# Three small expert tiles moved into the list of tiles, and routing in five batches instead of eight

### What does this kernel compute?

```python
h = einsum('bct,bcd->bdt', x, cond_weights[conditions]).reshape(4096, 256)
scores = sigmoid(h @ gate_w.T)                       # [4096, 32]
sb = scores + gate_bias
# group score: sum of the two largest of each group; the best 2 groups stay
# top 8 of what is left; weights = scores there / their sum * 2.5
lat = h @ fc1_w.T                                    # [4096, 128]
a = square(relu(einsum('tl,eil->eti', lat, w1))) * cw.T[:, :, None]
routed = einsum('eti,eli->tl', a, w2) @ fc2_w.T
shared = square(relu(h @ shared_up_w.T)) @ shared_down_w.T
out = x + (shared + routed)
```

### Which lines change?

The three small tiles stand at places 4, 9 and 14 (counted from 0) of the list of 19. The 16 tiles of 512 rows keep their rule: even places take them from the front of the groups, odd places from the back. The routing goes by batches of 2, 2, 2, 1 and 1 blocks; an instruction that took 128 elements per partition for a block takes 256 for two. In a batch of two blocks POOL waits, before the second block, until all scatters so far have landed. The orders on PE, ACT, DVE and SP are arranged anew around this: the split of the last group's weights moves behind unit 13 of the shared expert, its store behind the padding, and SP reads two table entries instead of four before it loads the first weights.

```diff
-BATCHES = BLOCKS
-NB = BT
+BATCH_BLOCKS = [2, 2, 2, 1, 1]
+BATCHES = len(BATCH_BLOCKS)
+FIRST_BLOCK = [sum(BATCH_BLOCKS[:n]) for n in range(BATCHES + 1)]
+FIRST_TILE = [BT * n for n in FIRST_BLOCK]
+NT = [BT * n for n in BATCH_BLOCKS]
+NB = max(NT)
...
-ROWS_OF = [BT] * BIG_TILES + [BT * (GROUPS - 1 - n) // GROUPS for n in range(SMALL_TILES)]
+SMALL_AT = slice(4, 15, 5)
+SMALL_PLACES = list(range(X_TILES))[SMALL_AT]
+ROWS_OF = [BT * (GROUPS - 1 - SMALL_PLACES.index(n)) // GROUPS if n in SMALL_PLACES else BT for n in range(X_TILES)]
...
 # SP
+            store_shared(0)
+            next_x(0)
             store_split(0)
             load_raw(1)
-            store_shared(0)
-            next_x(0)
...
             store_shared(4)
-            store_split(3)
...
                 sp.dma_start(rows_dram[bass.ds(pad, BANK), :], pad_rows).then_inc(pads_stored, DMA)
-            for i in range(4):
+            store_split(3)
+            for i in range(2):
                 read_table(i)
-            for i in range(2):
                 read_group(i)
...
             load_rows(0)
-            for i in range(1, 3):
+            load_sid(1)
+            load_rows(1)
+            for i in range(2, 4):
+                read_table(i)
                 load_sid(i)
-            load_rows(1)
-            load_sid(3)
 # POOL
-                for n in range(NB):
+                for n in range(FIRST_TILE[k], FIRST_TILE[k + 1]):
+                    if n == FIRST_TILE[k] + BT:
+
+                        pool.wait_ge(rows_scattered, TOP_GROUPS * n * DMA)
                     for which in range(TOP_GROUPS):
...
 # DVE, one of many: the same instruction over NT[k] tiles
-                    step(dve.tensor_tensor(squared[:, :, :], root[:, :, :], root[:, :, :], ALU.mult))
+                    step(dve.tensor_tensor(squared[:, 0:NT[k], :], root[:, 0:NT[k], :], root[:, 0:NT[k], :], ALU.mult))
...
 # DVE, the order at the end of the routing
+            rest(9)
             group_scores(4)
             pick_groups(4)
+            add_shared(4)
+            rest(10)
             read_rank(4)
             slot_of_token(4)
+            largest(4)
+            mark(4)
+            combine_weights(4)
+            rest(11)
+            tile_table()
+            roots(4)
+            rest(12)
+            add_shared(5)
+            rest(13)
             rest_of_weights(3)
-            tile_table()
-            rest(10)
-            rest(11)
-            add_shared(5)
-            rest(12)
-            rest(13)
             add_shared(6)
```

More of the change, by code:

```diff
@@ L1 @@
+import itertools
 from contextlib import ExitStack
@@ L27 @@
 S_RING = 4
-BATCHES = BLOCKS
-NB = BT
+BATCH_BLOCKS = [2, 2, 2, 1, 1]
+BATCHES = len(BATCH_BLOCKS)
+FIRST_BLOCK = [sum(BATCH_BLOCKS[:n]) for n in range(BATCHES + 1)]
+BATCH_OF = [k for k, n in enumerate(BATCH_BLOCKS) for _ in range(n)]
+FIRST_TILE = [BT * n for n in FIRST_BLOCK]
+NT = [BT * n for n in BATCH_BLOCKS]
+NB = max(NT)
 SCORES_RING = 4
@@ L76 @@
 TILE0 = TRI0 + GROUPS * GROUPS
-FIRST0 = TILE0 + BIG_TILES * GROUPS
-REGION0 = FIRST0 + BIG_TILES
+FIRST0 = TILE0 + X_TILES * GROUPS
+REGION0 = FIRST0 + X_TILES
 SMALL0 = REGION0 + GROUPS
@@ L144, in adaln_ffn @@
         before = sb("before", [P, GROUPS, GROUPS])
-        scores = sb("scores", [P, SCORES_RING, NB, EXPERTS])
+        scores = sb("scores", [P, SCORES_RING, BT, EXPERTS])
         biased, work, masked, left = (
             rows_sb[:, n // 2, 2 * (n % 2):2 * (n % 2) + 2, :].rearrange("q j l -> q (j l)")
-            .rearrange("q (n e) -> q n e", e=EXPERTS)[:, 0:NB, :] for n in range(4))
-        cw, clamped, root, squared = (s_t[:, 0, n * NB * EXPERTS:(n + 1) * NB * EXPERTS]
+            .rearrange("q (n e) -> q n e", e=EXPERTS) for n in range(4))
+        cw, clamped, root, squared = (s_t[:, n // 2, (n % 2) * NB * EXPERTS:(n % 2 + 1) * NB * EXPERTS]
                                       .rearrange("q (n e) -> q n e", e=EXPERTS) for n in range(4))
@@ L170, in adaln_ffn @@
         t_skip = sb("t_skip", [1, GROUPS])
-        t_past = sb("t_past", [1, BIG_TILES, GROUPS])
-        t_jump = sb("t_jump", [1, BIG_TILES, GROUPS])
+        t_past = sb("t_past", [1, X_TILES, GROUPS])
+        t_jump = sb("t_jump", [1, X_TILES, GROUPS])
+        t_small_row, t_small_group = (sb(n, [1, SMALL_TILES]) for n in ("t_small_row", "t_small_group"))
         t_rest, t_rank = (sb(n, [1, GROUPS]) for n in ("t_rest", "t_rank"))
@@ L279, in three, with tiles_of @@
             return ((w_hi, v_hi), (w_lo, v_hi), (w_hi, v_lo))
+        def tiles_of(k):
+            return slice(FIRST_TILE[k], FIRST_TILE[k + 1])
         def scatters(k):
-            return (k + 1) * TOP_GROUPS * NB * DMA
+            return FIRST_TILE[k + 1] * TOP_GROUPS * DMA
         @block.sync
@@ L483, in scatter @@
                 pool.wait_ge(ids_ready, k + 1)
[L484 removed]
+                pool.wait_ge(lat_copied, FIRST_BLOCK[k + 1])
                 pool.wait_ge(s_ready, k + 1)
                 pool.wait_ge(idx_ready, k + 1)
[L487 removed]
+                for n in range(FIRST_TILE[k], FIRST_TILE[k + 1]):
+                    if n == FIRST_TILE[k] + BT:
+                        pool.wait_ge(rows_scattered, TOP_GROUPS * n * DMA)
                     for which in range(TOP_GROUPS):
                         pool.indirect_dma_start(
[L490 to L491 removed]
+                            rows_dram, bass.IndirectOffsetOnAxis(ap=slot_idx[:, which, n:n + 1], axis=0),
+                            payload[:, n, :], None).then_inc(rows_scattered, DMA)
             for k in range(BATCHES):
@@ L579, in rank @@
                 ranks[0] += 1
[L580 to L583, removed]
+                n, f = NT[k], FIRST_TILE[k]
+                pe.matmul(rank_ps[:, 0:n, :], tri[:, :], chosen[:, tiles_of(k), :], start=True, stop=False)
+                for d in range(1, n):
+                    last = pe.matmul(rank_ps[:, d:n, :], ones[:, :], chosen[:, f:f + n - d, :], start=False,
+                                     stop=k == 0 and d == n - 1)
                 if k > 0:
-                    last = pe.matmul(rank_ps[:, :, :], ones[:, :],
-                                     so_far[:, k - 1, :].unsqueeze(1).to_broadcast([P, NB, GROUPS]),
+                    last = pe.matmul(rank_ps[:, 0:n, :], ones[:, :],
+                                     so_far[:, k - 1, :].unsqueeze(1).to_broadcast([P, n, GROUPS]),
                                      start=False, stop=True)
@@ L737, in _ @@
             shared_down(4)
-            rank(3)
             shared_up(6)
@@ L743, in _ @@
             project(7)
-            rank(4)
+            rank(2)
             shared_down(6)
@@ L925, in _ @@
             latent_and_scores(7)
+            round_weights(2)
             relu_shared(8)
             square_shared(8)
+            relu_shared(9)
+            square_shared(9)
+            relu_shared(10)
+            square_shared(10)
+            relu_shared(11)
+            square_shared(11)
             round_weights(3)
-            for u in range(9, SHARED_UNITS):
+            for u in range(12, SHARED_UNITS):
                 relu_shared(u)
@@ L1010, in per_group, with over_group, scores_of @@
             def per_group(t):
-                return t[:, :, :].rearrange("q n g -> q (n g)")
-            def over_group(t):
-                return per_group(t).unsqueeze(2).to_broadcast([P, NB * GROUPS, GROUP_SIZE])
+                return t.rearrange("q n g -> q (n g)")
+            def over_group(t, k):
+                return per_group(t).unsqueeze(2).to_broadcast([P, NT[k] * GROUPS, GROUP_SIZE])
+            def scores_of(k):
+                f = FIRST_BLOCK[k] % SCORES_RING
+                return scores[:, f:f + BATCH_BLOCKS[k], :, :].rearrange("q b n e -> q (b n) e")
             def group_scores(k):
@@ L1019, in group_scores @@
                     dve.wait_ge(consts_ready, 2)
-                dve.wait_ge(scores_ready, k + 1)
-                step(dve.tensor_tensor(biased[:, :, :], scores[:, k % SCORES_RING, :, :],
-                                       bias_sb[:, :].unsqueeze(1).to_broadcast([P, NB, EXPERTS]), ALU.add))
+                dve.wait_ge(scores_ready, FIRST_BLOCK[k + 1])
+                step(dve.tensor_tensor(biased[:, 0:NT[k], :], scores_of(k),
+                                       bias_sb[:, :].unsqueeze(1).to_broadcast([P, NT[k], EXPERTS]), ALU.add))
@@ L1027, in group_scores @@
                 steps_done()
-                step(dve.tensor_reduce(per_group(count), grouped(work[:, :, :]), AX.X, ALU.add))
-                step(dve.scalar_tensor_tensor(grouped(left[:, :, :]), grouped(work[:, :, :]), -BIG,
-                                              grouped(biased[:, :, :]), ALU.mult, ALU.add))
+                step(dve.tensor_reduce(per_group(count[:, 0:NT[k], :]), grouped(work[:, 0:NT[k], :]), AX.X, ALU.add))
+                step(dve.scalar_tensor_tensor(grouped(left[:, 0:NT[k], :]), grouped(work[:, 0:NT[k], :]), -BIG,
```

(134 more changed lines are left out.)

102 lines of the change are left out of this document (28 added, 74 removed).

### What does the profiler show before the change?

How to read it: one execution, slowest core, us unless ns; L and a number is a source line. 1 busy time by engine, 2 the same in 40 slices (tenths; PEclk the granted TensorE clock), 3 DMA queues, 4 the chain that set the end, 5 groups by cost and what they waited for, 6 DMA issues and landing times. The chain is left out here.

```text
span 479.2 us, 7187 instructions
## 1 busy us (share of the span) xinstructions
PE 406.5 (85%) x2267; PEld 355.6 (74%) x2267; DVE 326.1 (68%) x709; ACT 253.4 (53%) x330; POOL 187.4 (39%) x156
## 2 busy tenths in 40 slices
PE   8687967888587649598999999999999999999830
PEld 8677957788567649595888888888888888889730
DVE  0369996899996562327878777887877877777300
ACT  1371531623053025517777877778777787777310
POOL 5010605714366720000145554444465544345542
PEclk9998997999698779979999999999999999999655
DMA  5996545155021284987599999998999889997732
GB/s 175 256 294 253 144 168 183 63 188 185 22 98 58 86 288 129 342 255 257 203 195 220 229 220 222 210 232 224 298 372 312 223 225 252 333 322 175 171 43 33
DMA packets 67403, 97.76 MB, mean 204 GB/s; under 512 B 19423, under 2 KB 48214, under 8 KB 66774
## 3 DMA queue, kind: packets, MB, share of 16 engines
q1 hardware_dynamic: 53362, 81.91, 52.2%
q0 software_dynamic: 13296, 15.08, 19.3%
q10 hardware_dynamic: 708, 0.32, 0.3%
HBM read 94.48 MB, written 30.18 MB: 260 GB/s over the span
## 5 line engine op out<-in xcount | busy, mean ns | idle before, releaser
L510 POOL DMA_INDIRECT out_x<-res,sid_sb x70 | 115.7, 1653 | 186.7 <-ACT res L886 85.1
L983 DVE TENSOR_TENSOR act_lo<-act_full,act_hi 128x1024 fp32r<-128x1024 f32 (+3 forms) x92 | 105.7, 1150 | 25.0 <-ACT act_full L852 17.7
L1242 DVE SCALAR_TENSOR_TENSOR scaled<-h_banks,cond_bd 128x1024 f32<-128x1024 f32 (+3 forms) x76 | 86.5, 1138 | 40.2 <-PE h_banks L669 40.1
L669 PE MATMUL h_banks<-xc_hi,w_ring 128*128 128x512 f32 (+3 forms) x304 | 95.3, 396 | 3.1 <-DMA w_ring<-w_dram 0.9
L489 POOL DMA_INDIRECT rows_dram<-payload,slot_idx x64 | 63.1, 986 | 77.0 <-DVE slot_idx L1142 59.7
L690 PE MATMUL y_banks<-act_hi,w_ring 128*128 128x512 f32 (+3 forms) x304 | 79.4, 384 | 1.6 <-ACT act_hi L850 1.6
L850 ACT ACTIVATE act_hi<-scaled 128x1024 fp32r<-128x1024 f32 (+3 forms) x76 | 75.0, 986 | 2.5 <-PE y_banks L690 1.6
L852 ACT ACTIVATE act_full<-scaled 128x1024 f32<-128x1024 f32 (+3 forms) x76 | 74.7, 983 | 0.0
L627 PE MATMUL y_banks<-small_hi,act_hi 128*128 128x256 f32 x128 | 42.5, 332 | 29.8 <-DVE act_lo L983 16.1
L690 PEld LDWEIGHTS y_banks<-act_hi,w_ring 128*128 128x128 f32 x304 | 56.8, 196 | 12.6 <-issue 1.2
L669 PEld LDWEIGHTS h_banks<-xc_hi,w_ring 128*128 128x128 f32 x304 | 52.0, 193 | 14.9 <-issue 5.1
(11 more groups left out here) (147 smaller groups left out, 668.8 us busy)
## 6 DMA issues: line engine op xcount, KB each, us to landing
w_ring<-w_dram SPq DMA_DIRECT2D x76, 512.0 KB
cond_bd<-s_dram SPq DMA_DIRECT2D x64, 512.0 KB, 5.3
w_dram<-w_ring SPq DMA_DIRECT2D x8, 1024.0 KB, 7.1
x_in<-in_x SPq DMA_DIRECT2D x8, 512.0 KB, 7.0
res<-in_experts_raw SPq DMA_DIRECT2D x4, 1024.0 KB, 9.5
out_x<-x_in SPq DMA_DIRECT2D x8, 512.0 KB, 3.2
rows_sb<-rows_dram SPq DMA_DIRECT2D x16, 256.0 KB, 5.0
rows_dram<-in_pad_rows SPq DMA_DIRECT2D x5, 328.0 KB, 3.7
```

The costliest lines, as they stand in the source:

```text
L510: pool.indirect_dma_start(out, bass.IndirectOffsetOnAxis(ap=sid_sb[:, i % SID_RING, j, GROUP_SIZE:PER_GROUP], axis=0), res[:, i % 2, j * H ...
L669: last = pe.matmul(h_banks[:, s, m * BANK:m * BANK + SIZE[i]], w, v, start=n == 0, stop=n == 2)
L983: dve.tensor_tensor(lo, full, hi.bitcast(f32), ALU.subtract).then_inc(act_lo_ready, 1)
L1242: dve.scalar_tensor_tensor(pair(scaled, i, u), h, 0.0, scale, ALU.max, ALU.mult).then_inc(scaled_ready, 1)
```

### What were the times without the change?

| | |
|---|---|
| time, median of 3 runs | 479.07 us (476.79 to 481.1) |
| time of the profiled execution / its span | 481.01 us / 479.2 us |
| busy: PE, DVE, ACT, POOL | 406.5, 326.1, 253.4, 187.4 us |
| first / last scatter of rows issued on POOL | 75.03 us / 170.62 us |
| first matmul of the experts | 212.22 us |
| last matmul | 460.63 us |
| last add to the output issued on POOL | 472.40 us |

### What was predicted before the run?

The prediction took VectorE to bound the kernel between 72 and 180 us. From 479 us it took 13 us for an earlier start of the experts and 1 us net for the new places: 465 us, range 451 to 477.

### What happened to the run time?

Change in run time: -3.6%.

The changed kernel takes 461.06 us (median of 4 runs, 458.83 to 462.87) where the kernel before takes 477.93 us on the same chip (4 runs, 475.76 to 481.1): a ratio of 0.964, with a 95% interval of 0.956 to 0.972. The profiled execution took 462.87 us, its span is 461.1 us.

What follows compares the result with a forecast made beforehand.

Steps and rivals of the forecast that it cites:

- The forecast 22 us: Routing on VectorE: three pairs of blocks, about 7.5 us saved for each, save about 22 us of VectorE time.
- I take 13 us off the start: Start of the experts: 13 us earlier, as the split behind unit 13 gives back some of VectorE's 22 us.
- the fewer table reads: SP's table reads before the experts' first weights: fewer of them win a little, with no size given.
- Net about -1 us: Small tiles spread out: about 10 us of stalls removed, against three more weight loads, a 5 us stall and 4 us.
- about 10 us of stalls removed at the end: End of the kernel: small tiles starve TensorE there; run among full tiles, they remove about 10 us of stalls.
- a stall of 5 us behind the 128-row tile: Behind the 128-row tile: its successor's scales and weights have little time to load, a stall of some 5 us.
- 4 us for a last tile with four adds: End of the list: the last tile has four adds instead of one, which costs some 4 us.

### Why was the prediction right, and where it was not?

The prediction was 465 us (451 to 477), as 479 less 13 us for an earlier start of the experts and 1 us at the end. The kernel took 461.06 us, so direction and size of the sum hold. That the sum came so close is in part luck, since two errors partly cancel: in the profiled executions the experts started 26.7 us earlier, twice what was forecast, and the rest grew by 8.6 us instead of shrinking by 1.

**The main cause is the doubled routing instructions.** The prediction said that VectorE bounds the first stage (its row shows this for 108 to 144 us; from 144 to 180 us VectorE is busy only 20.58 of 36 us), that a routing instruction on 256 elements takes about 0.43 us where two on 128 take 0.59, and that three pairs of blocks save about 22 us of VectorE. The trace has 0.425 us for 256 and 0.294 for 128 elements. With each two-block step run block after block, and the new order, scatters and places kept, the table of tiles was ready 24.8 us later, the experts started 24.3 us later (209.8 instead of 185.5 us), and the kernel took 1.017 times the time of before instead of 0.964. So 24.3 of the 26.7 us of the first stage, and more than the whole gain of the change, hang on the number of short instructions ahead of the table. Of the 24.8 us at the table, 18.3 are busy time of VectorE (326.2 less 307.9 us), for 123 instructions less (705 less 582). The forecast 22 us were counted with 48 instructions less for each pair of blocks, where it is 41, at nearly the price that was measured. The rest is not isolated, but part of it stands between dependent instructions, which start 0.46 us apart at 0.425 us and 0.33 apart at 0.29 (at 98.97 and 99.43 us, and at 120.79 and 121.12 us of the changed kernel).

Of the duration itself, the Trainium skill says the same: in "VectorE: DVE Perf Modes", section "The TRN2 errata — SBUF-src ops pay a fixed extra latency per instruction", a float32 addition of two tensors with N elements per partition takes (N + 151) / 0.96 ns, measured there at N of 512 and 2048. An estimate by that for the multiplications here is 291 and 424 ns for 128 and 256 elements. By that, the trace agrees.

**The step that failed first: "I take 13 us off the start."** The prediction let the split of the last weights, which now stands behind unit 13 of the shared expert, eat some 9 of the 22 us. It does cost something: from the first padding transfer (the table) to the token numbers the way grew from 28.7 to 33.0 us, and TensorE waited 15.24 us instead of 5.00 there. But that is 4.3 us and not 9. And the prediction had no term for the new order, which brings the table forward by 6.5 us on its own (175.0 to 168.5 us with the routing run block after block) and so more than pays for it: the experts then start 2.4 us earlier. Nearly the whole saving of the doubled instructions therefore reaches the start of the experts. What the fewer table reads win, which the prediction called a little, is not isolated: the weights now have to wait for the store of the split, which is issued only behind the padding.

**The step that failed second: "Net about -1 us" for the new places.** The prediction counted about 10 us of stalls removed at the end, against a stall of 5 us behind the 128-row tile and 4 us for a last tile with four adds. With the small tiles put back at the end and all else kept, the kernel took 0.945 of the time of before; with the new places alone it took 1.020. So the places cost about 2%, some 9 to 10 us, in either kernel, and the change without them would have gained 26 us instead of 17. The 10 us were not won. Copies of results waited for earlier adds three times in either kernel: 13.1 us in all in the kernel before, all at the end (from 445.96 us on), and 15.5 us in the changed kernel, by copies that start at 375.20, 390.30 and 405.30 us. From the first expert matmul to the last pass of the experts it is 246.7 us before (212.2 to 458.9) and 248.7 after (185.5 to 434.2). The way from that pass to the end of the span, for which the prediction had 4 us more, has grown by 6.6 us, from 20.3 to 26.9.

What the trace shows of the mechanism is a chain of adds that falls behind. The adds of one tile wait until those of the tile before have landed. In the changed kernel this wait is 6.4 to 8.0 us at the four full tiles at places 10 to 13, which follow each other. Then comes the 128-row tile at place 14: its result is there soon, and the copy of it (the 128x256 one below) waits 6.38 us for adds, ScalarE's next work behind it, and TensorE, already at the full tile that follows, behind ScalarE. The prediction had a stall at this place, but for scales and weights that come late; in the rows it comes from the adds. TensorE waits for weights only 1.7 us in all in the second stage, and no wait of VectorE there is put down to scales. With the new places alone in the kernel before, the same copy waits 7.45 us. The rows are POOL, ScalarE and TensorE of the changed kernel in order of time, then the last two tiles:

```profile
375.86 1.55 POOL L526 DMA_INDIRECT out_x<-res,sid_sb  x1 [7.74 <-issue]
...
390.30 0.39 ACT L900 ACTIVATE res<-t_banks 128x256 f32<-128x256 f32 x1 [6.38 <-DMA out_x<-res,sid_sb]
390.58 1.05 ACT L864 ACTIVATE act_hi<-scaled 128x1024 fp32r<-128x1024 f32 x1
...
391.68 1.20 PE L707 MATMUL y_banks<-act_hi,w_ring 128*128 128x512 f32 x4 [2.50 <-ACT act_hi L864]
391.77 1.55 POOL L526 DMA_INDIRECT out_x<-res,sid_sb  x1 [8.01 <-issue]
```

```profile
438.27 1.55 POOL L526 DMA_INDIRECT out_x<-res,sid_sb  x1 [2.98 <-issue]
...
448.31 1.55 POOL L526 DMA_INDIRECT out_x<-res,sid_sb  x1 [2.92 <-issue]
...
453.88 1.55 POOL L526 DMA_INDIRECT out_x<-res,sid_sb  x1 [0.30 <-issue]
```

The same in the kernel before, where the adds of full tiles follow each other at the pace of TensorE, some 13 us a tile:

```profile
363.32 1.55 POOL L510 DMA_INDIRECT out_x<-res,sid_sb  x1 [5.93 <-DMA out_x<-res,sid_sb]
...
376.38 1.79 POOL L510 DMA_INDIRECT out_x<-res,sid_sb  x1 [5.64 <-DMA out_x<-res,sid_sb]
```

In the changed kernel one tile of four adds takes 15.9 us from 375.86 to 391.77 us. At the end, with the DMA share at 0.4 to 0.5, one takes 10.0 us (438.27 to 448.31), and two of them stand behind the last matmuls, where before there were three, two and one adds.

Why the adds land late is left open. The changed kernel moves 106.1 MB instead of 97.8, some four loads of 2 MB more (the prediction had three), and the DMA share is 1.07 and 1.02 from 324 to 372 and from 372 to 408 us; the kernel before has 1.02 and 0.88 there. That the loads are the reason is not shown. Left without three of them, the kernel scattered from 451.8 to 465.3 us, and the profile of its shortest execution still has adds that wait 6.2 to 8.3 us and a copy that waits 6.04; only the stretch behind the last pass of the experts was shorter, 21.3 us instead of 26.9, though its last tile has four adds too. With the small tiles at places 4, 11 and 18, so that the last tile has a single add, the kernel took 0.958, which the runs do not tell from 0.964. So the four adds of the last tile, which the prediction priced, are not shown to be the cost either.

### What carries over to other kernels?

Where an engine is full of short dependent instructions, count instructions and not elements: joining two blocks halves the fixed part of each (the two durations, 0.294 and 0.425 us, put it at about 0.16 us), and here the saving reached the end almost one for one, because the engine's last product (the table) opened the next stage. Odd-sized work at the end of a list looks like waste in the busy rows, yet moving it into the list cost 2% here: a short tile asks for its place in the chain of adds before that chain is ready, and the stall only changes its place. Price the chain that drains results, with its waits, before the engine that makes them. When two parts of a change have separate mechanisms, run each alone: here their ratios multiplied to that of the whole, and one of the two was a loss.

### What did the runs show of the hardware?

The wait of an indirect add for those of the tile before was 2.9 to 3.3 us at the end of the two kernels, with the DMA share at 0.3 to 0.5, and 4.6 to 8.0 us in stretches where the share was above 1; in between the traces have values from 3.8 to 7.8 us. The same four adds thus took 10.0 us or 15.9 us from tile to tile, though their issue on POOL took 1.55 to 2.24 us each.
